# Keys and the divide ahead of the spreads, and expert weights loaded one expert at a time, in a fused attention and expert layer

## The edit

VectorE does the denominators, the divide and the split of the keys ahead of the two spreads of window 0. TensorE, and ScalarE with it, make the keys of an even slot ahead of the turned values and the turned rows. SP loads the weights of one expert in each odd step from 1 to 13, and of the eighth in step 2, where it loaded two experts in each even turn of the loop (steps 4, 6, 8 and 10); the waits for all weights count the doubled number of transfers.

```diff
--- before.py
+++ after.py
@@ -483,15 +483,15 @@
                 if s == 3:
                     eng.wait_ge(const_ready, 1)
                     eng.dma_start(routed[SPARE:SPARE + P, :], pad[:, :]).then_inc(spare_written, 16)
-                if s is None and t[1] % 2 == 0:
-
-                    e = t[0] * 4 + (t[1] - 4)
+                if s == 2 or t[1] % 2 and has(s, 1, STEPS - 3):
+
+                    e = E - 1 if s == 2 else t[0] * 2 + (t[1] - 1) // 2
                     for c, w in enumerate((w1, w2)):
-                        eng.dma_start(w_up[:, bass.ds(e, 2), c, :],
-                                      w[bass.ds(e, 2)].rearrange("e h f -> h e f")).then_inc(experts_loaded, 16)
+                        eng.dma_start(w_up[:, bass.ds(e, 1), c, :],
+                                      w[bass.ds(e, 1)].rearrange("e h f -> h e f")).then_inc(experts_loaded, 16)
                     for held, w in ((w_gate, wg), (w_down, w3)):
-                        eng.dma_start(held[:, bass.ds(e, 2), :, :].rearrange("p e c n -> p (e c) n"),
-                                      w[bass.ds(e, 2)].rearrange("e (c p) n -> p (e c) n", p=P)).then_inc(experts_loaded, 16)
+                        eng.dma_start(held[:, bass.ds(e, 1), :, :].rearrange("p e c n -> p (e c) n"),
+                                      w[bass.ds(e, 1)].rearrange("e (c p) n -> p (e c) n", p=P)).then_inc(experts_loaded, 16)
                 if has(s, 4, STEPS - 1):
 
                     v = later(t, -4)
@@ -737,7 +737,7 @@
                     send(later(n, -4))
 
             eng.wait_ge(early_chain, EARLY_LINKS)
-            eng.wait_ge(experts_loaded, 16 * (2 * E + 4))
+            eng.wait_ge(experts_loaded, 16 * (4 * E + 4))
             run_end(piece, tile_slot)
             for i in range(8):
                 eng.wait_ge(y_sent[i], 16 * ((TILES - 1 - i) // 8 + 1))
@@ -841,12 +841,12 @@
                 odd = t[1] % 2 and has(s, -3, STEPS - 5)
                 if has(s, 0, STEPS - 1):
                     exps(t, 0)
+                if t[1] % 2 == 0 and has(s, -2, STEPS - 4):
+                    keys(unit_at(t, 2))
                 if has(s, 3, STEPS + 2):
                     x1_T(later(t, -3))
                 if odd:
                     tokens_T(unit_at(t, 3))
-                if t[1] % 2 == 0 and has(s, -2, STEPS - 4):
-                    keys(unit_at(t, 2))
                 if has(s, 2, STEPS + 1):
                     heads_T(later(t, -2))
                 if s == -2:
@@ -1157,14 +1157,14 @@
                 if find:
                     find_top(top_t, 0, 0)
                     find_top(top_t, 0, 1)
-                if find:
-                    spread_top(top_t, 0, 0)
-                    spread_top(top_t, 0, 1)
                 if adds:
                     denominators(res_t)
                     divide(res_t)
                 if t[1] % 2 == 0 and has(s, -2, STEPS - 4):
                     split_keys(unit_at(t, 2))
+                if find:
+                    spread_top(top_t, 0, 0)
+                    spread_top(top_t, 0, 1)
                 if s == -2:
                     beside_maxima()
                 if routes:
```

## The program it belongs to

```python
x = x + attention(x)          # 16 heads of 8, key j allowed for query i if j <= i and i - j < 64
x = layernorm(x)
logits = x @ gate_w + gate_b  # 8 experts
topv, topi = top_k(logits, 2); probs = softmax(topv)
for e in range(8):
    we = sum(probs * (topi == e))
    x1 = x @ w1[e] + b1[e]; x2 = x @ w2[e] + b2[e]
    y = silu((x1 * x2) @ wg[e] + bg[e]) @ w3[e] + b3[e]
    out = out + we * y
x = layernorm(x + out)
```

## Where the time went without the edit

| | |
|---|---|
| median of 3 runs | 310.36 us (310.13 to 312.89) |
| the profiled execution's own time | 313.03 us |
| its span in the profile | 311.2 us |
| TensorE matmul busy | 242.1 us (78%) |
| TensorE weight load busy | 176.1 us (57%) |
| VectorE busy | 215.5 us (69%) |
| ScalarE busy | 153.9 us (49%) |
| GpSimd busy | 160.6 us (52%) |
| DMA | 36.50 MB, mean 117 GB/s |
| mean granted TensorE clock | 0.925 |

### Its profile

How to read it: one execution, slowest core, us unless ns; L and a number is a source line. 1 busy time by engine, 2 the same in 40 slices (tenths; PEclk the granted TensorE clock), 3 DMA queues, 4 the chain that set the end, 5 groups by cost and what they waited for, 6 DMA issues and landing times.

```text
span 311.2 us, 7631 instructions
## 1 busy us (share of the span) xinstructions
PE 242.1 (78%) x1791; PEld 176.1 (57%) x1791; DVE 215.5 (69%) x714; ACT 153.9 (49%) x410; POOL 160.6 (52%) x290
## 2 busy tenths in 40 slices
PE   2489699999798969598597888699999999996000
PEld 1157476767486748376354655457766766764000
DVE  6499568898688868746736676677877767774091
ACT  3548477786687758236125633244444344342043
POOL 6646024776656675627653472223365545546151
PEclk9999799999899999969759999999999999999555
DMA  4664562676958575784320112211111111100522
GB/s 127 193 154 135 154 169 76 196 224 175 259 155 243 173 209 177 205 267 157 102 72 1 35 45 69 77 45 44 46 52 40 40 42 52 40 26 7 188 117 102
DMA packets 30756, 36.50 MB, mean 117 GB/s; under 512 B 4716, under 2 KB 25838, under 8 KB 30592
## 3 DMA queue, kind: packets, MB, share of 16 engines
q1 hardware_dynamic: 27632, 29.69, 33.1%
q0 software_dynamic: 2336, 4.37, 4.1%
q10 hardware_dynamic: 752, 2.03, 1.9%
HBM read 25.48 MB, written 11.05 MB: 117 GB/s over the span
## 4 chain that ended last, share of the span: by engine, by line
PE 48%; DVE 15%; issue 13%; DMA 8%; SPq 5%; POOL 5%; ACT 3%; DVEq 1%; POOLq 0%; ACTq 0%
PE bank L1582 9%; PE bank L1554 8%; PE bank L1545 6%; PE bank L1416 3%; PE bank L1397 3%; PE bank L1401 3%; PE bank L1577 2%; DVE top L958 2%; DVE shift L968 2%; PE bank L1570 2%; DMA expert_out<-probs,tile_x 2%; DMA routed<-rows,place 2%; SPq L409 2%; PE bank L1380 2%; DMA k_stack<-k_scratch 1%
## 5 line engine op out<-in xcount | busy, mean ns | idle before, releaser
L717 POOL DMA_INDIRECT expert_out<-probs,tile_x x39 | 40.5, 1038 | 57.7 <-DVE probs L1276 55.6
L817 ACT ACTIVATE probs<-bank 128x512 f32<-128x512 f32 x64 | 34.8, 592 | 22.2 <-PE bank L1401 20.5
L666 POOL DMA_INDIRECT routed<-rows,place x32 | 33.2, 1037 | 21.8 <-issue 17.0
L1582 PE MATMUL bank<-w_up,x_unit 128*128 x78 | 42.1, 623 | 0.0
L1554 PE MATMUL bank<-w_gate,x_all 128*128 x156 | 40.4, 382 | 0.5 <-DVE v_aug L1267 0.5
L1281 DVE TENSOR_TENSOR w_rows<-bank,b_up 128x512 f32<-128x512 f32 x39 | 26.9, 689 | 17.8 <-PE bank L1582 17.7
L1545 PEld LDWEIGHTS bank<-w_down,xT 128*128 128x128 f32 x156 | 20.3, 190 | 31.4 <-issue 31.4
L968 DVE TENSOR_TENSOR shift<-top,delta_block 64x256 fp32r<-64x256 f32 x64 | 29.1, 455 | 12.3 <-PE bank L1401 9.7
L1397 PE MATMUL bank<-q_stack,k_stack 128*128 128x256 f32 x128 | 28.1, 301 | 11.6 <-issue 9.7
L892 ACT COPY x_unit<-bank 128x128 f32<-128x128 f32 x39 | 10.3, 265 | 53.9 <-PE bank L1562 53.9
L958 DVE TENSOR_REDUCE top<-bank 128x4 f32<-128x384 f32 x64 | 33.5, 549 | 2.5 <-PE bank L1380 1.7
(11 more groups left out here) (177 smaller groups left out, 532.0 us busy)
## 6 DMA issues: line engine op xcount, KB each, us to landing
k_stack<-k_scratch SPq DMA_DIRECT2D x28, 160.0 KB, 3.3
q_stack<-q_scratch SPq DMA_DIRECT2D x62, 64.0 KB, 2.2
tile_x<-routed SPq DMA_DIRECT2D x39, 65.0 KB, 1.8
k_scratch<-k_parts SPq DMA_DIRECT2D x7, 320.0 KB
q_scratch<-q_parts SPq DMA_DIRECT2D x8, 256.0 KB, 3.4
w_up<-in_L_ffn_w_dram SPq DMA_DIRECT2D x8, 256.0 KB, 4.3
w_gate<-in_L_ffn_wg_dram SPq DMA_DIRECT2D x4, 512.0 KB, 5.2
b_up<-in_L_ffn_b_dram SPq DMA_DIRECT2D x2, 1024.0 KB, 9.1
```

The costliest lines, as they stand in the source:

```text
L666: eng.indirect_dma_start(routed, bass.IndirectOffsetOnAxis(ap=place[i][:, k:k + 1], axis=0), rows[i][:, k, :], None, bounds_check=SPARE + ...
L717: eng.indirect_dma_start(expert_out, bass.IndirectOffsetOnAxis(ap=tile_x[i][:, P:P + 1].bitcast(I32), axis=0), y[i][:, :], None, bounds_ch ...
L817: eng.activation(probs[t[1] % 2][a][:, 512 * h:512 * h + 512], t_bank[h][:, :], ACT.Exp).then_inc(probs_ready, 1)
L1582: eng.matmul(up_bank[:, :], tile_xT[n[1] % 2][:, :], of_expert(w_up, e[0])).then_inc(up_made, 1)
```

## Measured

Run time went down by 3.0%.

The changed kernel takes 304.08 us (median of 10 runs, 300.47 to 305.62) against 313.58 us for the kernel before beside it (10 runs, 310.13 to 316.12): ratio 0.9698, 95% interval 0.9643 to 0.9753. It is faster by 3.0%, about 9.5 us. The three runs of the kernel before that stand with its profile (median 310.36 us) are among these ten. Its profiled execution took 304.99 us, with a span of 303.2 us.

What follows compares the result with a forecast made beforehand. The prediction took the attention steps as bound by TensorE, broken by waits through VectorE or the stacked keys. It summed 310.4 - 1.5 (divide) - 1.5 (sooner keys) - 1 (loads) = 306.4 us, with a range of 301 to 312.

Steps and rivals of the forecast that it cites:

- the two reorders: Attention steps: divide ahead of two spreads on VectorE, counted at 1.5 us; keys of even steps made sooner, another 1.5 us.
- The step on the loads: Steps 4 to 11: halved expert loads shorten SP's waits for scatters and queries' store, against doubled issues; 1 us net.
- The step on the divide: Attention steps: two 0.42 us spreads leave VectorE's path ahead of the divide, shortening TensorE's eight waits; counted 1.5 us.
- The step on the sooner keys: Even steps: keys' split starts 0.84 us sooner, store and reload follow, shortening waits ahead of shifted scores; estimated 1.5 us.
- The way to the other side: Even steps: VectorE idles about 0.6 us at the divide, early loads delay first stacks; 315 us, slower by over 1% 0.17.

## Afterwards

### Why the prediction was right, and where its sum was wrong

**The outcome.** The prediction was 306.4 us, 4.0 us or 1.3% faster than the 310.4 us that it started from; measured were 304.08 us, 9.5 us or 3.0% faster than the 313.58 us of the kernel before beside it (ratio 0.9698). Direction and range hold. The sum doesn't: all three terms had the wrong size. The loads, put down at 1 us, brought some 7.5 us by themselves, and the two reorders, put down at 3 us, brought nothing by themselves that the times resolve. That the two times lie only 2.3 us apart is partly luck, as the kernel before was 3.2 us slower in this comparison than in the three runs that the prediction started from.

**The main cause** is the place and size of the expert loads in the DMA queue. Two experts' weights, 1280 KB, were issued just ahead of the queries' store, a 256 KB transfer to DRAM; the queries' read waits for that store to land, and the keys' store and reads are issued behind the read. TensorE waits for the whole chain ahead of its shifted scores, which need the stacked queries and keys. With the new loads alone the kernel took 306.21 us against 314.23 us (ratio 0.9761, 0.9675 to 0.9846). The order was isolated: two experts loaded in the odd steps behind the queries' store gave 307.56 us (0.9811), and the same transfers in the same steps directly ahead of the store 321.37 us (1.0237, against 313.06 us of before). Part of that swap's price is SP's own time for issuing the weights first, 2.2 us a step, and part the later landing; no run parts them.

In the kernel before, the queries' store of step 11 was issued 0.8 us behind the last of 1280 KB, landed 6.5 us later, and its read went out after 6.57 us; in the changed kernel it was issued ahead of 640 KB, landed in 2.1 us, and its read went out after 3.16 us. The Trainium skill says in "DMA: Bandwidth & Descriptors", section "Queues, rings and completion order", that what one sequencer issues goes to its own row of rings, one on each DMA engine, and that an engine consumes the descriptors of a ring in order. The swap above agrees: over the stores of steps 5, 7, 9 and 11, the store landed 6.5 us after its issue on average (26.1 / 4) with the weights ahead of it, against 2.4 us (9.6 / 4) with them behind it.

**The step on the loads failed in its size.** The prediction put down 1 us for thinner traffic and shorter waits of SP, against double the number of issues. Its mechanism was there, SP's wait for the queries' store fell from 10.7 to 3.1 us and that for the scatters from 24.6 to 14.6 us, but the loads alone were worth 2.4% (1.5 to 3.3%), some 7.5 us. The prediction gave these waits no part in TensorE's. They stood in front of it: from the queries' store of step 5 to the last shifted scores the kernel before took 80.1 us and that with the new loads alone 71.9 us. Of these 8.2 us, TensorE's idle time gave 5.0 us (12.8 to 7.8) and its busy time 3.2 us (67.3 to 64.1), as its granted clock there was 1.00 against 0.94. The issues do cost something: with four issues of weights behind the store the read of step 11 went out after 3.16 us, and with none there, in the kernel with one expert in even steps, after 2.20 us. That is small against the landing that was won.

**The step on the divide failed.** Two spreads taken from ahead of the divide were counted at 1.5 us. The wait that it named did go: with VectorE's order alone TensorE's waits for the divided values fell from 6.4 to 1.9 us. But the ratio of that kernel was 1.0023 (0.9976 to 1.007), so at best 0.8 us. Part of the wait came back at once, as TensorE's wait for the maxima ahead of the next scores rose from 1.6 to 3.8 us, and the longest wait ahead of the shifted scores stayed at 3.7 us. From the queries' store of step 5 to the last shifted scores the profile has 78.9 us against 80.1 us. TensorE's idle time there fell from 12.8 to 9.1 us, but its busy time rose from 67.3 to 69.8 us, at a granted clock of 0.91 against 0.94. The queries' stores landed no sooner (23.6 us over four steps, 22.7 before), so the stacks were still late; that this alone set the pace is argued and not shown.

**The step on the sooner keys failed too.** It was counted at 1.5 us. With all new orders and the old loads the ratio was 0.9961 (0.9913 to 1.0008), so both order terms together are worth between nothing and 0.9%, against the 3 us (1.0%) put down. The keys' store is issued behind the queries' read, and that read was late: in this kernel the delays from the queries' store to its read in steps 5, 7, 9 and 11 add to 23.1 us, as before. A split that is ready sooner waits in the line.

**The way to the other side** was named with 315 us: VectorE idle at the divide in even steps, and loads from step 1 in the way of the first stacks. VectorE's wait at the denominators did appear (8.2 us in eight waits), but it took the place of its wait at the spreads (9.7 us in six before), which is gone. A cost of the early loads isn't shown: with the new loads alone the queries' store of step 5 was issued at 66.7 us, against 65.4 us before, but with two experts in odd steps, where no weights at all are loaded ahead of that store, at 67.2 us. These are single profiles, and about 1 us is far less than was won behind it.

**Open.** Whether the orders are worth more once the loads are out of the way isn't settled: changed kernel 0.9698 against 0.9761 with the loads alone, with overlapping intervals. In the profiles the kernels with the new orders reach the queries' store of step 5 some 2 us sooner than the others (63.6 us with all orders and 63.3 us with VectorE's alone against 65.4 us before; 64.5 us in the changed kernel against 66.7 us with the loads alone), and keep about that lead in the span; the times of the kernels don't resolve it. Nor were halving and moving told apart in the changed kernel: each alone gave nearly the same (one expert in even steps 0.9819, two experts in odd steps 0.9811), both together 0.9761. The scatters were not tried by themselves. In the kernel before they can't have held the queries' reads, which went out within 0.3 us of the landing of the store; in the changed kernel SP's wait for them can be part of what is left.

### What to carry to other kernels

Where one queue carries both a bulk prefetch and a short transfer that the next compute step waits for, issue the bulk behind the short one, or in pieces small enough to be through before it: here the order alone was worth 4% (307.56 against 321.37 us). Read the time from the issue of a short transfer to its landing and to its first consumer's issue, and what was issued ahead of it, before counting how busy the queue is. And a wait that a reorder removes is only won if the same engine has no later wait in that step that takes up the time: here 6.4 us of waits shrank to 1.9 us, and no gain could be measured.

### What the runs showed of the hardware

The DMA engines moved the same 36.50 MB before and after, with a mean of 117 and 120 GB/s over the span. From the queries' store of step 5 to the last shifted scores their busy share was 0.70 before and 0.71 after, so by their share of busy time they don't look like a limit; the delay of single transfers does. A 256 KB store landed 2.1 us after its issue with nothing just ahead of it, and 4.1 to 7.0 us after it behind 1280 KB.

The kernel before lost TensorE's clock besides. Its table by stretches at the longest wait (us, busy of PE, PEld, DVE, ACT, POOL, granted clock, DMA share, GB/s):

```profile
129.00:133.00 4.00, 0.32 (x3) 0.10 (x1) 1.89 (x8) 0.27 (x2) 2.77 (x8) 0.77 0.86 255
133.00:138.00 5.00, 5.00 (x34) 4.09 (x34) 1.63 (x6) 1.73 (x4) 1.88 (x2) 0.50 1.04 345
```

Behind the wait of 3.7 us for the stacked keys, in 4 us with 0.32 us of matmuls, TensorE ran at 0.50, which is 1.2 GHz, and two shifted-score matmuls took 0.76 us where they take 0.48 us at the full clock. In the changed kernel the same wait is 1.8 us, and the two matmuls behind it took 0.47 us:

```profile
124.11 0.47 PE L1397 MATMUL bank<-q_stack,k_stack 128*128 128x256 f32 x2 [1.76 <-issue]
```

Its clock dips there too, to 0.66 over the 4 us that follow (124 to 128 us), so it isn't spared, but it loses less. A late transfer is paid twice in this kernel, once as the wait and once in slow matmuls behind it. The same table from the queries' store of step 5 to the last shifted scores, before and then with the new loads alone:

```profile
65.40:145.50 80.10, 67.31 (x706) 53.94 (x705) 59.63 (x237) 50.89 (x126) 50.17 (x106) 0.94 0.70 206
66.70:138.60 71.90, 64.06 (x709) 51.93 (x710) 59.77 (x237) 50.64 (x126) 51.10 (x106) 1.00 0.71 197
```

TensorE did the same work there in 3.2 us less busy time. In the changed kernel it was 0.8 us less, at a granted clock of 0.98, and 7.9 us less idle time. These are single profiles.
